# Routing tokens by a scatter inside the attention loop instead of a gather per expert slot

## The edit

The table `ys` gets one part for each expert, each large enough for all tokens. In the attention loop, every second step works out the destination of 8 tiles (expert chosen, rank by a matmul against the counts so far, carried from pair to pair), and GpSimd scatters each tile's rows, of 387 numbers, to that place with an indirect DMA; the row carries the unnormalised attention output, the residual, the gate row, the token's output row and its scale and shift. The rows wait in a ring of 6 groups in SBUF, whose gate part is filled once by a DMA. Two GpSimd operations leave the loop: one is folded into bias columns, one moves to VectorE. The tail keeps the counts of the experts and the list of slot starts; the one-hot matrices, their matmuls and the index arithmetic of the tail go. `run_experts` loads each slot's 128 consecutive rows by an ordinary DMA of SP from an address in a register, up to 20 slots ahead, and ScalarE normalises the tile. The 16 stores of the gate row to `ys` in the attention of layer 1 go. The core of the diff:

```diff
...
 SLOTS = 71
+CAP = B * T + P
...
 
-                    sp.wait_ge(gw_ready, 1)
-                    rows = A["ys"][1:1 + B * T, :].rearrange("(g n p) f -> g p n f", p=P, n=4)
-                    for g in range(NT // 4):
-                        sp.dma_start(rows[g][:, :, 2 * P:], K.gw[:, :].unsqueeze(1).to_broadcast([P, 4, P])).then_inc(gw_out, 16)
...
-            pool.tensor_tensor(K.U[:, ds(4 * g, 4), :], h[:, :, :], over(K.bo[:, :]), ALU.add).then_inc(h3_ready, 1)
+            wait(pool, h_T, g - UG + 1)
...
-        def pool_shift(pool, g):
-
-            pool.wait_ge(mx_ready, g + 1)
-            wait(pool, ex_ready, g)
-            pool.tensor_tensor(s2[:, :, :], sm[:, :, :], mx[:, :].unsqueeze(2).to_broadcast([P, 16, 32]),
-                               ALU.subtract).then_inc(s2_ready, 1)
+        def vec_shift(v, g):
+            v.wait_ge(mx_ready, g + 1)
+            v.tensor_tensor(sm[:, :, :], sm[:, :, :], mx[:, :].unsqueeze(2).to_broadcast([P, 16, 32]),
...
         def vec_u(v, g):
+
             v.wait_ge(w_ps, g + 1)
-            v.wait_ge(h3_ready, g + 1)
-            wait(v, u_ready, g)
-            u = K.U[:, 4 * g:4 * g + 4, :].rearrange("p a f -> p (a f)")
-            v.tensor_tensor(u, pU[:, :], u, ALU.add).then_inc(u_ready, 1)
+            v.wait_ge(h_ready, g + 1)
+            if g >= RG:
+                v.wait_ge(rows_out[g % RG], 64 * (g // RG))
+            v.tensor_tensor(S[:, ring(g), 0:P], pU[:, :].rearrange("p (a f) -> p a f", f=P), U[:, held(g), :], ALU.add)\
+             .then_inc(u_ready, 1)
...
+        def vec_spread(v, link, r):
+
+            mean0, m20, mean1, m21 = (ubn[:, :, i] for i in (1, 2, 4, 5))
...
+            link(v.scalar_tensor_tensor(out=ustd[:, :], in0=udiff[:, :], scalar=P / 4.0, in1=udiff[:, :],
+                                        op0=ALU.mult, op1=ALU.mult))
...
+        def act_std(act, r):
+            act.wait_ge(var_done, r + 1)
+            act.activation(ustd[:, :], uvar[:, :], ACT.Sqrt, bias=K.eps[:, 0:1], scale=1.0 / P).then_inc(std_done, 1)
+
+        def vec_rstd(v, link, r):
+            v.wait_ge(std_done, r + 1)
+            v.reciprocal(S[:, pair(r), 3 * P + 1], ustd[:, :]).then_inc(rstd_done, 1)
+            v.wait_ge(rstd_done, 3 * r + 2)
+            v.scalar_tensor_tensor(out=S[:, pair(r), 3 * P + 2], in0=udiff[:, :], scalar=-0.5, in1=S[:, pair(r), 3 * P + 1],
+                                   op0=ALU.mult, op1=ALU.mult).then_inc(rstd_done, 1)
+
...
+            wait(v, pos_ps, r)
+            link(v.tensor_tensor(lg[:, :, :], pL[:, 0:8 * E].rearrange("p (n e) -> p n e", e=E),
+                                 by_e(S[:, pair(r), 3 * P + 1]), ALU.mult))
+            link(v.tensor_tensor(lg[:, :, :], lg[:, :, :], c8[:, :].unsqueeze(1).to_broadcast([P, 8, E]), ALU.add))
+            link(v.tensor_reduce(best[:, :], lg[:, :, :], AX.X, ALU.max))
+            link(v.tensor_tensor(pick[:, :, :], lg[:, :, :], by_e(best[:, :]), ALU.is_ge))
+            link(v.tensor_tensor(pick[:, :, :], pick[:, :, :], ties, ALU.mult))
+            link(v.tensor_reduce(first[:, :], pick[:, :, :], AX.X, ALU.max))
+            link(v.tensor_tensor(hot[:, :, 1:9].rearrange("p e n -> p n e"), ties, by_e(first[:, :]), ALU.is_equal))
+            v.tensor_tensor_scan(upto[:, :, :].rearrange("p e n -> p (e n)"), reset[:, :, :].rearrange("p e n -> p (e n)"),
+                                 hot[:, :, :].rearrange("p e n -> p (e n)"), 0.0, ALU.mult, ALU.add).then_inc(hot_ready, 1)
...
+        def pe_rank(pe, r):
+
+            pe.wait_ge(hot_ready, r + 1)
+            pe.matmul(pos, before[:, :], hot[:, :, 1:9], start=True, stop=False)
+            pe.matmul(pos, ones[:, :], upto[:, :, 0:8], start=False, stop=True).then_inc(pos_ps, 1)
...
+        def vec_dest(v, link, r):
+            v.wait_ge(pos_ps, r + 1)
+            wait(v, hot_ready, r + 1)
...
+            if r >= 2:
+                for g in (2 * r - 4, 2 * r - 3):
+                    v.wait_ge(rows_out[g % RG], 64 * (g // RG + 1))
+            v.tensor_copy(dest[:, r % 2, :], posf[:, :]).then_inc(dest_ready, 1)
+            if r < G // 2 - 1:
+                link(v.tensor_copy(hot[:, :, 0], upto[:, :, 8]))
+
+        def pool_rows(pool, g):
+
+            pool.wait_ge(dest_ready, g // 2 + 1)
+            pool.wait_ge(rstd_done, 3 * (g // 2) + 3)
+            pool.wait_ge(u_ready, g + 1)
+            pool.wait_ge(xb_in[g % RG], 16 * (g // RG + 1))
+            for t in range(4):
+                at = 4 * (g % 2) + t
+                pool.indirect_dma_start(out=A["ys"], out_offset=bass.IndirectOffsetOnAxis(
+                                            ap=dest[:, g // 2 % 2, at:at + 1], axis=0),
+                                        in_=S[:, 4 * (g % RG) + t, :], in_offset=None, bounds_check=E * CAP - 1, oob_is_err=False)\
+                    .then_inc(rows_out[g % RG], 16)
 
...
             if there(s):
                 vec_reciprocal(v, s - 1)
             if there(s):
                 vec_max(v, s)
+                vec_shift(v, s)
             if there(s - 1):
                 vec_probs(v, s - 1)
                 vec_transpose(v, s - 1)
+            if s >= 7 and s % 2 == 1:
+                vec_dest(v, link, (s - 7) // 2)
+            if s >= 5 and s % 2 == 1:
+                vec_rstd(v, link, (s - 5) // 2)
+            if s >= 6 and s % 2 == 0:
+                vec_choose(v, link, (s - 6) // 2)
             if there(s - 3):
                 vec_u(v, s - 3)
                 vec_stats(v, s - 3)
+            if s >= 4 and s % 2 == 0:
+                vec_spread(v, link, (s - 4) // 2)
 
         def pool_step(pool, s):
             if there(s + 3):
-                pool_h3(pool, s + 3)
                 pool_xb(pool, s + 3)
-            if there(s):
-                pool_shift(pool, s)
             if there(s + 4):
                 pool_h(pool, s + 4)
+            if there(s - 7):
+                pool_rows(pool, s - 7)
 
...
                     sp.dma_start(K.X[:, 4 * g:4 * g + 4, :], xs[g]).then_inc(x_in[g], 16)
-                sp.dma_start(below[:, :], A["k_below"]).then_inc(tab_in, 16)
...
+                sp.dma_start(S[:, :, 2 * P:3 * P], K.gw[:, :].unsqueeze(1).to_broadcast([P, 4 * RG, P])).then_inc(gate_in, 16)
+                for i in range(SLOTS - NT):
+                    at = E * CAP + P * i
+                    sp.dma_start(A["ys"][at:at + P, :], A["k_pad"]).then_inc(pads_out, 16)
+
+                def sp_xb(sp, g):
+
                     sp.wait_ge(xb_ready, g + 1)
-                    sp.dma_start(rows[g][:, :, P:2 * P], K.X[:, 4 * g:4 * g + 4, :]).then_inc(row_out, 16)
+                    if g >= RG:
+                        sp.wait_ge(rows_out[g % RG], 64 * (g // RG))
+                    sp.dma_start(S[:, ring(g), P:2 * P], K.X[:, 4 * g:4 * g + 4, :]).then_inc(xb_in[g % RG], 16)
 
                 def sp_step(sp, s):
                     if there(s + 2):
                         sp_kx(sp, s + 2)
                     if there(s - 1):
                         sp_ax(sp, s - 1)
-                    if there(s + 1):
-                        sp_rows(sp, s + 1)
-
-                sp.dma_start(A["ys"][0:1, :], kx[0:1, 0, 1, 0:3 * P]).then_inc(y_out, 16)
+                    if there(s - 3):
+                        sp_xb(sp, s - 3)
+
                 run(sp, sp_step)
                 sp_ax(sp, G - 1)
-                for g in range(G):
-                    sp.wait_ge(yn_ready, 4 * g + 4)
-                    sp.dma_start(rows[g][:, :, 0:P], K.U[:, 4 * g:4 * g + 4, :]).then_inc(y_out, 16)
-                sp.wait_ge(row_out, 16 * G)
-                sp.wait_ge(y_out, 16 * (G + 1))
+                for g in range(G - 3, G):
+                    sp_xb(sp, g)
...
+                    sp.dma_start(A["ys"][ds(at, P), :], A["k_pad"]).then_inc(pads_out, 16)
...
             def _(pe):
+                pe.wait_ge(tab_in, 5 * 16)
+                pe.wait_ge(ones_set, 1)
                 run(pe, pe_step)
...
-                run(v, vec_step, before={k: lambda k=k: x_stats(k) for k in x_groups})
+                v.wait_ge(tab_in, 5 * 16)
+                v.memset(reset[:, :, :], 1.0).then_inc(chain, 1)
+                v.tensor_copy(hot[:, :, 0], caps[:, :]).then_inc(chain, 1)
+                count[0] += 2
+                v.wait_ge(chain, count[0])
+                link(v.memset(reset[:, :, 0:1], 0.0))
+                run(v, lambda v, s: vec_step(v, s, link), before={k: lambda k=k: x_stats(k) for k in x_groups})
...
-                def logits_of(bank, lo, hi):
-                    w = work[:, lo:hi, :]
...
+                v.wait_ge(sum_ps, 1)
+                link(v.tensor_copy(filled, sums))
+                v.tensor_copy(pad_at[:, :], filled).then_inc(pads_ready, 1)
+                link(v.scalar_tensor_tensor(out=count_, in0=caps[:, :], scalar=-float(P), in1=filled,
+                                            op0=ALU.mult, op1=ALU.add))
```

(106 more changed lines are left out.)

287 lines of the change are left out of this document (118 added, 169 removed).

## The computation

```python
def _moe(x, Wg, W1, b1, W2, b2):
    xf = x.reshape(S * B, D)
    idx = jnp.argmax(xf @ Wg.T, axis=-1)
    for e in range(E):
        m = (idx == e)[:, None].astype(xf.dtype)
        h = jax.nn.relu(xf @ W1[e] + b1[e])
        out = out + m * (h @ W2[e] + b2[e])
```

## The kernel as it stood

| what | value |
|---|---|
| time, median of 3 runs | 1144.01 us (1142.39 to 1147.08) |
| profiled execution: its own time, its span | 1145.93 us, 1144.1 us |
| busy PE / DVE / ACT / POOL | 915.6 / 864.9 / 643.3 / 767.7 us |
| TensorE clock granted, mean | 0.926 |
| DMA moved | 61.21 MB, mean 53 GB/s |
| first expert slot's gather issued | 891.35 us |

### Profiler output for the unedited kernel

The page is one execution under the profiler, slowest core; times in us unless marked ns, Lnnn a source line. Parts: engine busy times, 40 slices in busy tenths (PEclk is TensorE's granted clock), DMA queues, the critical chain, the costliest instruction groups (busy, mean ns, idle before and its releaser), DMA issues. The chain is left out here.

```text
span 1144.1 us, 24978 instructions
## 1 busy us (share of the span) xinstructions
PE 915.6 (80%) x5505; PEld 665.8 (58%) x5505; DVE 864.9 (76%) x2699; ACT 643.3 (56%) x1629; POOL 767.7 (67%) x643
## 2 busy tenths in 40 slices
PE   3799999999788688888888864899975287877784
PEld 2566666666456445555555542567755277767674
DVE  2589999999859769889889876866679165666665
ACT  1555555554289566676676644877556154445452
POOL 2288888888632189999999975978400636666554
PEclk9899999999989899999999996999988678888897
DMA  7340000000000320000000016334424412222220
GB/s 221 92 124 1 0 0 0 0 0 0 1 3 0 88 61 19 9 18 18 9 18 18 10 40 160 98 94 102 101 65 119 124 49 83 78 79 75 79 61 21
DMA packets 67647, 61.21 MB, mean 53 GB/s; under 512 B 8132, under 2 KB 54672, under 8 KB 67570
## 3 DMA queue, kind: packets, MB, share of 16 engines
q1 hardware_dynamic: 59602, 41.61, 13.3%
q0 software_dynamic: 6816, 18.17, 5.2%
q10 hardware_dynamic: 1152, 0.52, 0.2%
HBM read 30.90 MB, written 21.43 MB: 46 GB/s over the span
## 5 line engine op out<-in xcount | busy, mean ns | idle before, releaser
L464 PE MATMUL a_pS<-a_kv,utri 128*128 128x360 f32 (+3 forms) x768 | 264.6, 481 | 18.3 <-POOL a_kv L455 8.3
L455 POOL TENSOR_TENSOR a_kv<-a_qk,a_vv 128x1152 f32<-128x1152 f32 (+1 forms) x128 | 264.0, 2063 | 13.2 <-DVE a_qk L429 13.2
L464 PEld LDWEIGHTS a_pS<-a_kv,utri 128*128 128x128 f32 x768 | 136.1, 190 | 99.8 <-issue 25.5
L560 POOL TENSOR_TENSOR a_tt<-a_tt 128x576 f32<-128x576 f32 (+1 forms) x128 | 156.8, 1225 | 50.3 <-DVE a_tt L544 45.6
L544 DVE TENSOR_TENSOR a_tt<-a_pS,a_qk 128x360 f32<-128x360 f32 (+3 forms) x384 | 181.0, 526 | 10.6 <-PE a_pS L464 7.7
L1834 POOL DMA_INDIRECT x_yl<-ys,row x71 | 69.3, 976 | 121.3 <-SPq L1844 55.8
L1780 PE MATMUL x_pZ<-w,x_hT 128*128 x568 | 89.0, 307 | 27.0 <-issue 14.5
L572 DVE TENSOR_REDUCE a_nd<-a_tt 128x144 f32<-128x720 f32 (+3 forms) x128 | 104.4, 816 | 0.0
L1840 POOL DMA_INDIRECT out_dram<-x_o,row_z x71 | 76.8, 1081 | 34.1 <-issue 21.5
L510 ACT ACTIVATE a_tt<-a_pI 128x144 f32<-128x144 f32 (+1 forms) x96 | 40.0, 417 | 105.7 <-PE a_pI L472 105.7
L1780 PEld LDWEIGHTS x_pZ<-w,x_hT 128*128 128x128 f32 x568 | 79.7, 217 | 32.2 <-issue 32.0
(11 more groups left out here) (284 smaller groups left out, 2315.2 us busy)
## 6 DMA issues: line engine op xcount, KB each, us to landing
ys<-gw SPq DMA_DIRECT2D x16, 256.0 KB, 3.7
X<-xs SPq DMA_DIRECT2D x16, 256.0 KB, 4.9
kx<-m_kc SPq DMA_DIRECT2D x64, 64.0 KB, 2.0
ys<-X SPq DMA_DIRECT2D x16, 256.0 KB, 2.5
ax<-m_pc SPq DMA_DIRECT2D x64, 64.0 KB, 2.0
ys<-U SPq DMA_DIRECT2D x16, 256.0 KB
xs<-X SPq DMA_DIRECT2D x15, 256.0 KB, 2.3
w<-in_L_ffn_W_dram SPq DMA_DIRECT2D x1, 2048.0 KB
```

The lines of the kernel that those rows point to most:

```text
L455: pool.tensor_tensor(kv[:, t % 2, :, :, :], kk.unsqueeze(2).to_broadcast([P, H, J, D]), vv[:, t, :, :].unsqueeze(3).to_broadcast([P, H, J, ...
L464: pe.matmul(pS[c][:, 0:(h1 - h0) * SC], K.utri[:, :], flat[:, h0 * SC:h1 * SC], start=True, stop=True).then_inc(u_done, 1)
L560: pool.tensor_tensor(tt[:, t % 2, :, :, D // 2:D], tt[:, t % 2, :, :, D // 2:D], tt[:, t % 2, :, :, 0:D // 2], ALU.add).then_inc(half_done, 1)
```

## Expected

The prediction took GpSimd's summed work, with waits, to set the loop's step and TensorE the slots' rate. From 1144 us, -9 tail, +12 loop, +18 start and -6 stall gave 1159 us, range 1122 to 1185.

## Measured

The kernel now needs 2.7% more time.

The changed kernel takes 1176.05 us (median of 8 runs, 1173.67 to 1177.62), the kernel before 1144.13 us on the same chip: the ratio is 1.0272 with an interval of 1.0256 to 1.0288, so it is slower by 32 us. The profiled execution spans 1173.0 us, against 1144.1. Busy are now PE 914.5, DVE 873.4, ACT 656.5 and POOL 716.0 us: hardly anything moved in the sums except GpSimd, which does 52 us less.

A forecast was written before the change was run, and what follows sets the result against it.

The forecast's parts named there:

- The loop, forecast +12: Batch attention loop: GpSimd 8.8 us a step, nearer 9.5 with waits, against 8 before; nine steps at 1.3 us more cost 12.
- The slots, forecast 0 for their rate: Expert slots: their rate is left unchanged, as TensorE sets it.
- -6 for the stall: Start of the experts, 902 to 914.57 us: engines but GpSimd stand during gathers; perhaps half of 12 us comes back.
- The tail, forecast -9: Routing tail, second to last values matmul to experts' first weight load: 56 us before, about 47 after, 9 less.
- The 28 scatters: Tail: scatters of the last seven groups, issued after the loop at 0.95 us plus 0.30 before each, take 35 us.
- The 12 us put at what follows: Tail after the scatters: landing, barrier, address load, the slot's load and its normalising, put at 12 us.
- The start, forecast +18: Batch attention start: engines wait for tables and gate row behind 3.1 MB of tiles, 20 to 32 us; 18 charged.
- The strongest case for the other side (1120 us): Start waits hide behind tile loads, the whole 12 us stall goes, scatters keep up, tail shrinks 20 us more: about 1120.

## Looking back

### What the prediction had right and wrong

The direction was right and the forecast, 1159 us, too low by 17: it expected 15 us more where 32 were measured. Its terms were off by far more, in both directions. The main cause of the measured 32 us is the loop of the batch attention: from the first to the last scores matmul it went from 118.2 to 177.9 us, 59.8 us more, where the forecast charged 12.

**The loop, forecast +12, measured +59.8: the step that failed.** The forecast added up each engine's busy time for a step (GpSimd 8.8 us, 9.5 with waits, VectorE 8.2) and took the largest for the step. The sums were not too low: in steps 7 to 11 of the 15, VectorE is busy 7.7 us a step and GpSimd 7.5. But the step is set by a ring of handoffs. The routing operations were put in VectorE's fixed order between the softmax and the sum that frees TensorE's output bank; TensorE's next scores stand behind the projection that waits for that bank; and so the latencies of both engines, and in odd steps ScalarE's square root, add up to 12.5 to 14.5 us where before a step took 7.9. Three runs show it. Moving the sum ahead of the scale and the choice, and the rank matmuls one step later, with all work kept, took 17 us off the kernel (1159.42 us), and the first seven steps, in which no scatter is issued, went from 68.2 us to 56.1, which is the 56.5 of before; the one among them that holds the square root and no choice went from 12.8 to 7.9. With the indirect scatters replaced by ordinary stores steps 7 to 11 took 67.7 us, as the 67.4 of the changed kernel. With the choice and the rank left out, the steps that had held the choice fell from 14.4 and 14.5 us to 8.4 and 8.9, and those with the scale did not fall. TensorE's mean granted clock in the loop also went from 0.97 to 0.80; how much of the ring's length is due to that no run separates.

**The scatters are a second cost, and the forecast counted them only as GpSimd's time.** In the last three steps, where up to eight go out in a row, spreading them took the time from 42.4 to 34.3 us, and ordinary stores in their place to 31.8, against 22.0 before. With the choice and the rank left out, VectorE and ScalarE stood 4.96 and 5.35 us in one step until a run of four scatters was out. In steps 7 to 11 their price is hidden: without the scatters the routing alone holds the step as long. How far that stretch falls without scatters and with all of the routing out of the ring is open, since it was not tried.

**The slots, forecast 0 for their rate and -6 for the stall, measured -57.8.** "TensorE sets the slots' rate" was wrong: in the kernel before it was busy 172 of 228 us there, at a clock of 0.86. A slot with two indirect DMAs of GpSimd took 3.3 us, with one it takes 2.4, and TensorE is then busy 155 of 170 us. Giving the changed kernel one more indirect gather a slot, which nothing reads, brought 170.3 us up to 252.5. So the gathers' price was not only the 12.55 us in which the engines stood at the start of the experts, of which the forecast gave back half; it was paid at every slot. The 12.55 us are a part of the 57.8.

**The tail, forecast -9, measured +18.6 by the forecast's own marks.** From the second to last values matmul to the first slot it was put at 47 us and took 74.8, after 56.2 before. (From the last scores, as in the stages above, the difference is +11.8; the rest lies in the loop's end.) The 28 scatters were priced at 35 us in a row. With the four of the last step they went out from 911.59 to 967.39 us, 55.8 us, because they come in groups that wait for the destinations (8.97 and 6.20 us before two of them), while TensorE, at a mean granted clock of 0.55 in the tail, does the remaining attention. The 12 us put at what follows were about right, 13.9. Of these 10.9 pass before the first slot load is issued: SyncE stores the padding rows at eight addresses from registers, 15.89 us from 958.04, and the load comes 4.3 us behind the last of these. With ordinary stores for the scatters the tail from the last scores was 59.0 us instead of 75.7.

**The start, forecast +18, measured +16.5: right, by the rows of the old stretch.** The engines were to wait for tables and a gate row queued behind the tile loads, and they do: TensorE's first transpose waits until 715.76 for GpSimd, which waits 19.53 us for the gate row, and VectorE 16.35 us for a table. Loading the tables first, with GpSimd's wait for the gate row put off, gave back 8 us of the kernel in one run.

So +12 for +59.8, and -6 for -57.8: two large errors of opposite sign, of which the second was no more foreseen than the first, and that the total came within 17 us is luck. The strongest case for the other side (1120 us) named the end of the gathers' stall, which was the right place to look, but had it end at 12 us.

### What to carry to other kernels

Where engines follow fixed orders, a new operation costs its place, not its length: before summing busy times, follow the chain from one step's first operation back to the next step's, through every engine's order, and put new work behind the operation that releases another engine. Read a stage in which the busiest engine idles a quarter of the time as one that is held by something else, here GpSimd's gathers, and ask what goes when that goes. And if taking away one suspect gives little, see what the run has left in its place, and take away the other too before acquitting either.

### What the runs showed of the hardware

Runs of indirect DMAs issued by GpSimd slow the other engines down. In the changed kernel eight scatters go out from 883.89 to 893.84 us; in the last part of that, TensorE's small matmuls of some 0.3 us, with nothing that they wait for in the profile, come in ones and twos 0.7 to 1.4 us apart. TensorE goes on at its pace 1.7 us, and VectorE 1.9 us, behind the end of the last issue; the scores that VectorE needs were done at 891.16:

```profile
891.98 0.31 PE L1318 MATMUL m_pO<-ax,m_v 128*32 128x128 f32 x2 [0.29 <-issue]
...
892.86 0.98 POOL L1418 DMA_INDIRECT ys<-m_S,m_dest  x1 [0.30 <-issue]
...
894.09 0.30 PE L1318 MATMUL m_pO<-ax,m_v 128*32 128x128 f32 x2 [1.09 <-issue]
...
895.49 1.53 PE L1318 MATMUL m_pO<-ax,m_v 128*32 128x128 f32 x22 [0.40 <-issue]
...
895.69 0.69 DVE L1266 SCALAR_TENSOR_TENSOR m_sm<-m_pS,smask 128x512 f32<-128x512 f32 x1 [7.92 <-remote]
```

By what path the issues hold TensorE up is not shown by any run here. The Trainium skill, page "SBUF — State Buffer", section "SBUF: two separate sides", says that TensorE and ScalarE never wait on anyone at their memory ports; no run here tests the ports, and the waits above are there, so by that sentence their cause lies elsewhere.

VectorE's short operations stretch beside GpSimd's arithmetic: with the sum behind the destinations, the rank a step later and the scatters spread, one of 64 elements a partition took 2.74 us from 833.25, where its neighbours of that size took 0.21 and 0.22, while GpSimd ran two operations of 512 elements from 833.38 to 835.89. The Trainium skill, page "SBUF — State Buffer", section "Who interferes with whom", has VectorE, in an operation with two inputs in SBUF as here, and GpSimd share a pair of ports that one of them holds for a whole instruction; the trace agrees in that the operation ended 0.1 us behind GpSimd's second, although by the profile VectorE's had begun 0.13 us ahead of the first.

A change of ScalarE's table took 1.28 us each time, twice for every pair of groups, and VectorE stood 3.48 us for the square root between the two loads. The Trainium skill, page "ScalarE: Activation LUTs", section "What ACT_TABLE_LOAD costs", gives about 1283 ns for the load, which agrees; the drain of about 1380 ns that it adds to each switch does not show here, since the square root began 0.02 us behind the end of its load.
